# MLP with two of three blocks of the down projection in 16-bit pairs, and its LayerNorm rearranged

**Profiler page.** The page is one execution under the profiler, slowest core; times in us unless marked ns, Lnnn a source line. Parts: engine busy times, 40 slices in busy tenths (PEclk is TensorE's granted clock), DMA queues, the critical chain, the costliest instruction groups (busy, mean ns, idle before and its releaser), DMA issues.

```text
span 925.1 us, 16757 instructions
## 1 busy us (share of the span) xinstructions
PE 814.5 (88%) x5274; PEld 593.0 (64%) x5274; DVE 644.4 (70%) x1758; ACT 532.3 (58%) x1037; POOL 468.6 (51%) x803
## 2 busy tenths in 40 slices
PE   1379999999999879999558999799979999969997
PEld 1268888887888756777444565455645555547776
DVE  1457877877878437777457778868887776637775
ACT  2225434434434236777426788768858777737775
POOL 0366666666675402221332588568748866742221
PEclk9859999999999999999656799989989999979999
DMA  8312112112112000000000000000000000001111
GB/s 218 94 27 53 27 27 53 27 27 52 27 27 52 14 1 1 0 0 0 2 7 1 1 1 7 1 1 1 8 1 1 8 1 1 1 1 31 50 49 54
DMA packets 57734, 22.02 MB, mean 24 GB/s; under 512 B 20960, under 2 KB 57312, under 8 KB 57664
## 3 DMA queue, kind: packets, MB, share of 16 engines
q1 hardware_dynamic: 57664, 21.13, 9.0%
HBM read 11.49 MB, written 9.63 MB: 23 GB/s over the span
## 4 chain that ended last, share of the span: by engine, by line
PE 56%; POOL 12%; issue 11%; DVE 10%; DMA 6%; ACT 1%; SPq 0%; POOLq 0%; DVEq 0%; ACTq 0%
PE bank L1618 9%; PE bank L1680 6%; PE bank L1707 5%; POOL leafV L547 4%; PE bank L1598 4%; PE bank L1597 4%; POOL leaf_tmp L543 4%; PE bank L1684 3%; PE bank L1799 2%; PE bank L1721 2%; PE bank L1694 2%; PE bank L1693 2%; DMA ff<-R_dram 2%; PE bank L1715 2%; DMA leafV<-LT_dram 2%
## 5 line engine op out<-in xcount | busy, mean ns | idle before, releaser
L1306 DVE SCALAR_TENSOR_TENSOR arena<-bank,convw_sb,arena 128x510 f32<-128x510 f32 (+2 forms) x192 | 142.6, 745 | 34.7 <-ACT arena L824 30.0
L523 POOL TENSOR_TENSOR var_eps<-mv,eps_cols 128x4 f32<-128x4 f32 x66 | 13.9, 210 | 275.2 <-DVE mv L928 164.7
L600 POOL TENSOR_TENSOR arena<-arena 128x768 f32<-128x768 f32 x64 | 114.9, 1815 | 23.1 <-ACT arena L851 18.1
L1618 PEld LDWEIGHTS bank<-downT,ff 128*128 128x128 f32 x768 | 89.6, 192 | 8.7 <-DVE ff L1127 6.3
L1618 PE MATMUL bank<-downT,ff 128*128 128x128 f32 x768 | 91.3, 276 | 2.3 <-DVE ff L1127 2.3
L793 ACT ACTIVATE ff<-bank 128x512 f32<-128x512 f32 x96 | 56.8, 592 | 56.7 <-PE bank L1598 56.5
L1680 PE MATMUL bank<-xnT,win_sb 128*128 128x512 f32 x128 | 74.5, 668 | 4.2 <-DVE arena L1306 4.2
L845 ACT ACTIVATE arena<-bank 128x384 f32<-128x384 f32 x128 | 60.2, 489 | 30.3 <-PE bank L1696 29.9
L706 ACT ACTIVATE xn<-x_all,shift,rstd 128x128 f32<-128x128 f32 x136 | 55.6, 480 | 36.7 <-DVE shift L949 36.7
L543 POOL TENSOR_TENSOR leaf_tmp<-leafV 32x14 f32<-32x14 f32 (+6 forms) x224 | 55.8, 249 | 32.2 <-DMA leafV<-LT_dram 17.0
L713 ACT ACTIVATE ff<-bank 128x256 f32<-128x256 f32 (+2 forms) x80 | 33.9, 424 | 65.6 <-PE bank L1442 36.7
(11 more groups left out here) (191 smaller groups left out, 2060.8 us busy)
## 6 DMA issues: line engine op xcount, KB each, us to landing
LT_dram<-arena SPq DMA_DIRECT2D x16, 256.0 KB, 2.4
ff<-R_dram SPq DMA_DIRECT2D x16, 256.0 KB, 2.9
out<-x_all SPq DMA_DIRECT2D x8, 512.0 KB, 3.2
x_all<-in_L_attn_a_x SPq DMA_DIRECT2D x7, 512.0 KB, 7.0
tab<-in_tables SPq DMA_DIRECT2D x1, 513.0 KB, 5.2
x_all<-in_L_attn_a_x SPq DMA_DIRECT2D x2, 256.0 KB, 3.0
R_dram<-tab SPq DMA_DIRECT2D x2, 256.0 KB, 2.7
leafV<-LT_dram SPq DMA_DIRECT2D x16, 32.0 KB, 2.7
```

The lines of the kernel that those rows point to most:

```text
L600: nc.gpsimd.tensor_tensor(score[h], cb[g % 2], hgam[h], ALU.mult).then_inc(score_done, 1)
L1306: nc.vector.scalar_tensor_tensor(acc_of[:, :, s:SEQ], src_of[:, :, 0:SEQ - s], convw_sb[:, r, TAPS - 1 - s:TAPS - s], acc_of[:, :, s:SEQ], ...
L1618: last = mm(to, hidT[u][:, j, cols(t)], downT[:, j, :], start=(j == 0), stop=(j == FF_BLOCKS - 1))
```

**Starting point.**

| | before |
|---|---|
| time, median of 3 (lowest to highest) | 926.3 us (925.82 to 930.01) |
| profiled execution: its own time, its span | 926.93 us, 925.1 us |
| TensorE busy (share of the span) | 814.5 us (88%) |
| VectorE busy | 644.4 us (70%) |
| ScalarE busy | 532.3 us (58%) |
| GpSimd busy | 468.6 us (51%) |
| mean granted TensorE clock | 0.935 |
| chain that ended last | TensorE 56%, GpSimd 12%, issue 11%, VectorE 10%, DMA 6% |

**Task.**

```python
def _L0_ffn_ref(x, w_gate, w_up, w_down):        # HIDDEN = 384, DIM = 128, weights are int32 in -127..127
    wg, wu, wd = (_dequant(w, x.dtype) for w in (w_gate, w_up, w_down))   # w * (1 / 127)
    gate = jnp.einsum('bsd,hd->bsh', x, wg)
    up = jnp.einsum('bsd,hd->bsh', x, wu)
    h = jax.nn.silu(gate) * up
    return jnp.einsum('bsh,dh->bsd', h, wd)

x = x + attention(_layernorm(x))       # delta-rule attention over 256 tokens of each sequence
x = x + _L0_ffn_ref(_layernorm(x), w_gate, w_up, w_down)
x = x + state_space(_layernorm(x))     # gated state-space layer with a causal convolution
x = x + _L0_ffn_ref(_layernorm(x), w_gate, w_up, w_down)
return x                               # x is (32, 256, 128) float32; _layernorm has no weights, eps 1e-5
```

**Modification.**

- Two of the three hidden blocks of a group are split into a high 16-bit half `hh` (a conversion by ScalarE) and a low half `hl` (a subtraction by GpSimd). The down projection of these two blocks is two 16-bit matmuls each, with 16-bit weights `down16`; the third block stays in float32.
- The statistics, the reciprocal standard deviation and the shift of both groups of a pair are held in shared tiles of 8 columns; GpSimd computes one power and VectorE one shift for a pair.
- ScalarE normalises tiles 0 and 1 of a group, GpSimd tiles 2 and 3.
- For all pairs but the first of a stage, the low half of x is formed from the PSUM bank that holds the transposed tokens, not from their copy in SBUF.
- The loops over the pairs of ScalarE and VectorE are unrolled; TensorE keeps its loop.
- The first statistics of a stage, now of both groups of the pair, stand ahead of the first `low_x`.

```diff
@@ -35,6 +35,8 @@
 FF_BLOCKS = HIDDEN // P
+SPLIT_BLOCKS = 2
+ACT_TILES = 2
 CONV_BLOCKS = (INNER + 2 * STATE) // P
...
@@ -129,7 +131,7 @@
         downT = sb("downT", [P, FF_BLOCKS, DIM])
-        gate16, up16 = sb("gate16", [P, HIDDEN], f16), sb("up16", [P, HIDDEN], f16)
+        gate16, up16, down16 = (sb(n, [P, HIDDEN], f16) for n in ("gate16", "up16", "down16"))
         wmax, wmin, widest, widest_all = (sb(n, [P, 1]) for n in ("wmax", "wmin", "widest", "widest_all"))
@@ -140,6 +142,8 @@
         shift = [sb(f"shift{u}", [P, GROUP_TILES]) for u in U]
+        pair_mv, pair_var = sb("pair_mv", [P, STREAMS * GROUP_TILES, 2]), sb("pair_var", [P, STREAMS * GROUP_TILES])
+        pair_rstd, pair_shift = ([sb(f"{n}{k}", [P, STREAMS * GROUP_TILES]) for k in range(2)] for n in ("pair_rstd", "pair_shift"))
         xn = [sb(f"xn{u}", [P, GROUP]) for u in U]
@@ -150,6 +154,8 @@
         arena = [sb(f"arena{u}", [P, ARENA]) for u in U]
+
+        hh, hl = ([arena[u][:, k * GROUP:(k + 1) * GROUP].bitcast(f16) for u in U] for k in range(2))
...
@@ -581,9 +594,40 @@
             def ffn(run):
+
+                def pair_ln(p):
+
+                    n = pair_n(run, p)
+                    pool.wait_ge(mv_done, done(n + 1))
+                    nc.gpsimd.tensor_tensor(pair_var[:, :], pair_mv[:, :, 1], eps_cols[:, :], ALU.add).then_inc(var_done, STREAMS)
+                    pool.wait_ge(var_done, done(n + 1))
+                    pool.wait_ge(xn_done, done(n - 3))
+                    nc.gpsimd.tensor_tensor(pair_rstd[p % 2][:, :], pair_var[:, :], half_neg[:, :], ALU.pow).then_inc(rstd_done, STREAMS)
+
+                def normalise_rest(p, u):
+
+                    n = pair_n(run, p)
+                    pool.wait_ge(shift_done, done(n + 1))
+                    pool.wait_ge(tr_done, done(n + u - 2))
+                    for t in range(ACT_TILES, GROUP_TILES):
+                        at = u * GROUP_TILES + t
+                        last = nc.gpsimd.tensor_scalar(xn[u][:, cols(t)], tile_at(p, u, t), pair_rstd[p % 2][:, at:at + 1],
+                                                       pair_shift[p % 2][:, at:at + 1], ALU.mult, ALU.add)
+                    last.then_inc(xn_rest[u], 1)
+
+                def low_hidden(i, u, j):
+
+                    pool.wait_ge(hh_done[u], nth(SPLIT_BLOCKS * (i + PAIRS * run) + j + 1))
+                    nc.gpsimd.tensor_tensor(of_block(hl[u], j), hidT[u][:, j, :], of_block(hh[u], j), ALU.subtract).then_inc(hl_done[u], 1)
+
+                pair_ln(1)
                 for i in range(PAIRS):
                     for u in U:
-                        ln_rstd((2 * run + 1) * PAIRS + i + 1, u)
+                        normalise_rest(i + 1, u)
+                        for j in range(SPLIT_BLOCKS):
+                            low_hidden(i, u, j)
+                    if i + 2 <= PAIRS:
+                        pair_ln(i + 2)
...
@@ -761,7 +796,7 @@
                         nc.scalar.activation(dst, begin_bank[n][:, 0:HIDDEN], ACT.Copy).then_inc(ffT_done, 1)
-                    for n, dst in enumerate((gate16[:, :], up16[:, :])):
+                    for n, dst in enumerate((gate16[:, :], up16[:, :], down16[:, :])):
                         nc.scalar.activation(dst, begin_bank[n][:, 0:HIDDEN], ACT.Copy).then_inc(ffT_done, 1)
@@ -770,6 +805,17 @@
             def ffn(run):
+                def normalise(p, u):
+
+                    n = pair_n(run, p)
+                    act.wait_ge(shift_done, done(n + 1))
+                    act.wait_ge(tr_done, done(n + u - 2))
+                    for t in range(ACT_TILES):
+                        at = u * GROUP_TILES + t
+                        last = nc.scalar.activation(xn[u][:, cols(t)], tile_at(p, u, t), ACT.Identity,
+                                                    scale=pair_rstd[p % 2][:, at:at + 1], bias=pair_shift[p % 2][:, at:at + 1])
+                    last.then_inc(xn_done, 1)
+
                 def high_x(k, i, u):
@@ -780,7 +826,7 @@
                     feature_major(k, u, 0)
-                    if u == 0 or not (isinstance(i, int) and i == PAIRS - 1):
+                    if i + 1 < PAIRS:
                         high_x(k, i + 1, u)
@@ -793,17 +839,23 @@
+                    def high_hidden(j):
+                        act.wait_ge(hid_done[u], nth(n + j + 1))
+                        nc.scalar.activation(of_block(hh[u], j), hidT[u][:, j, :], ACT.Copy).then_inc(hh_done[u], 1)
+
                     gate(0)
...
                     gate(1)
-                    normalise((2 * run + 1) * PAIRS + i + 1, u, (i + 1) % PAIRS)
+                    high_hidden(0)
+                    normalise(i + 1, u)
+                    high_hidden(1)
                     gate(2)
...
                 ffn_half(0, 0, None)
-                with act.Fori(0, PAIRS - 1) as i:
+                for i in range(PAIRS - 1):
                     ffn_half(1, i, i)
...
@@ -1104,10 +1137,30 @@
+                def pair_stats(p, u):
+
+                    n = pair_n(run, p) + u
+                    dve.wait_ge(x_done, done(n - GROUPS))
+                    for t in range(GROUP_TILES):
+                        last = nc.vector.bn_stats(stats[u][:, t, :], tile_at(p, u, t))
+                    last.then_inc(stats_done, 1)
+                    dve.wait_ge(stats_done, done(n))
+                    nc.vector.memset(carrier[u][:, :], 0.0)
+                    for t in range(GROUP_TILES):
+                        last = nc.vector.bn_aggr(pair_mv[:, u * GROUP_TILES + t, :], stats[u][:, t, :])
+                    last.then_inc(mv_done, 1)
+
+                def pair_shifts(p):
+
+                    dve.wait_ge(rstd_done, done(pair_n(run, p) + 1))
+                    nc.vector.scalar_tensor_tensor(pair_shift[p % 2][:, :], pair_mv[:, :, 0], -1.0, pair_rstd[p % 2][:, :],
+                                                   ALU.mult, ALU.mult).then_inc(shift_done, STREAMS)
+
                 def low_x(i, u):
                     dve.wait_ge(xh_done[u], x_parts(run, i, u))
-                    nc.vector.tensor_tensor(xl[u][:, :], xnT[u][:, :], xh[u][:, :], ALU.subtract).then_inc(xl_done[u], 1)
+                    full = xnT[u] if i == 0 else bank[u][0]
+                    nc.vector.tensor_tensor(xl[u][:, :], full[:, :], xh[u][:, :], ALU.subtract).then_inc(xl_done[u], 1)
@@ -1116,8 +1169,6 @@
-                    nxt = (i + 1) % PAIRS
-                    k = phase * PAIRS + i + 1
                     n = FF_BLOCKS * (i + PAIRS * run)
@@ -1129,27 +1180,22 @@
                     if u == 0:
+                        pair_shifts(i + 1)
                         low_x(i, 1)
-                    else:
+                    elif i + 1 < PAIRS:
                         low_x(i + 1, 0)
                     hidden(1)
-                    if u == 0:
-                        stats_of(k, 1, nxt, PAIRS - 1)
-                    elif not (isinstance(i, int) and i == PAIRS - 1):
-                        stats_of(k + 1, 0, (i + 2) % PAIRS, PAIRS - 1)
+                    if i + 2 <= PAIRS:
+                        pair_stats(i + 2, u)
                     if prev is not None:
                         add_residual(1 - u, prev)
-                    if u == 0:
-                        shift_of(k, 1)
-                    elif not (isinstance(i, int) and i == PAIRS - 1):
-                        shift_of(k + 1, 0)
                     hidden(2)
+                for u in U:
+                    pair_stats(1, u)
                 low_x(0, 0)
-                stats_of(phase * PAIRS + 1, 0, 1, PAIRS - 1)
-                shift_of(phase * PAIRS + 1, 0)
                 ffn_half(0, 0, None)
-                with dve.Fori(0, PAIRS - 1) as i:
+                for i in range(PAIRS - 1):
                     ffn_half(1, i, i)
@@ -1612,10 +1658,15 @@
                     pe.wait_ge(hid_done[u], nth(FF_BLOCKS * (i + PAIRS * run + 1)))
+                    pe.wait_ge(hl_done[u], nth(SPLIT_BLOCKS * (i + PAIRS * run + 1)))
                     for t in range(GROUP_TILES):
                         for j in range(FF_BLOCKS):
-                            last = mm(to, hidT[u][:, j, cols(t)], downT[:, j, :], start=(j == 0), stop=(j == FF_BLOCKS - 1))
+                            if exact16 and j < SPLIT_BLOCKS:
+                                mm(to, of_block(hh[u], j)[:, cols(t)], down16[:, cols(j)], start=(j == 0), stop=False)
+                                mm(to, of_block(hl[u], j)[:, cols(t)], down16[:, cols(j)], start=False, stop=False)
+                            else:
+                                last = mm(to, hidT[u][:, j, cols(t)], downT[:, j, :], start=(j == 0), stop=(j == FF_BLOCKS - 1))
                     last.then_inc(down_mm, 1)
@@ -1626,6 +1677,7 @@
                     pe.wait_ge(hid_done[u], nth(FF_BLOCKS * (i + PAIRS * run) + 2))
+                    pe.wait_ge(xn_rest[u], nth(i + PAIRS * run + 1))
                     transposes(phase * PAIRS + i + 1, u, 0)
...
```

(30 more changed lines are left out.)

**Forecast.** TensorE sets the pace before; after, four engines stand nearly level in a ring of 10 to 10.6 us a pair. At 5.25 us a half, 14 us gained less some 2 us given back: 914 us, range 902 to 928.

**Outcome.** The edit saved 1.5% of the run time.

| | before | after |
|---|---|---|
| time, median | 928.15 us (4 runs, 925.82 to 931.66) | 915.55 us (4 runs, 907.89 to 917.09) |
| ratio after / before | | 0.9849, 95% interval 0.9809 to 0.989 |
| profiled execution: time, span | 926.93, 925.1 us | 914.96, 913.2 us |
| busy: TensorE, VectorE, ScalarE, GpSimd | 814.5, 644.4, 532.3, 468.6 us | 799.1, 639.1, 538.3, 562.0 us |

The kernel is 1.5% faster. Ratios are taken from fast runs alone; the one profiled run of the kernel with its down projection put back to float32 (939.15 us) was a slow one, so only the length of its steady half is read from it.

The account below looks back on a forecast made before the run.

Parts of the forecast that it names:

- the mechanism: MLP stages: TensorE sets the pace; sixteen down-projection instructions of a half become 16-bit ones, so a half gets shorter.
- Second condition: MLP half: ScalarE gives up two tiles of normalisation (0.85 us), takes two conversions at 0.63 us, going to 4.8 us.
- what TensorE saves: Down projection: sixteen 16-bit instructions at 0.065 us instead of 0.118 save 0.85 us a half, leaving TensorE 4.85 us.
- The ring: MLP pair: hidden block, high half, low half, power, shift, low x, hidden block; 10 to 10.6 us for two halves.
- the gain of a half: MLP half: expected to fall from 5.70 to 5.25 us, 0.45 us each, times 31 gives 14 us.
- What is given back: MLP stages: both groups' statistics before first low x, third weight conversion, low half before last down projection; some 2 us.
- The third weight conversion: One added conversion of weights, counted within the some 2 us given back; no size of its own.
- The rival of contention: MLP ring: GpSimd beside VectorE slows both, ring 11.6 us a pair, then 930 us; chance of slower 0.11.
- The other half of that rival: Down projection: 16-bit instructions cost as much as those they replace; part of the 930 us case, slower 0.11.

**Why the prediction was right, and which of its steps were off.**

The forecast was 914 us, from 926.3; the measured ratio is 0.9849 (0.9809 to 0.989), 915.55 against 928.15 us. The direction and the mechanism were right; that the number fits so closely is in part luck, as the last paragraph shows.

**Main cause.** TensorE was busy without a break in the steady stretch of the MLPs (49.00 of 49 us), and the change takes work from it. The down projection of a group, as two 16-bit matmuls for two of its three hidden blocks, fell from 2.68 to 2.00 us. One half of a pair (one group of 512 tokens through TensorE's list) fell from 5.70 to 5.03 us where TensorE sets it. With the down projection put back to float32, and all else of the change kept, a half took 5.71 us and the kernel 1.0028 (0.9996 to 1.006) of the time before. The 16-bit instructions are the gain; LayerNorm, the shared normalisation and the unrolled loops give none by themselves.

**Second condition, as forecast.** The prediction had ScalarE give up two tiles of normalisation against its new conversions, and come to 4.8 us for a half. The trace has 43.61 of 49 us, 4.5 us of a half of 5.08. GpSimd and VectorE, put at 4.5 us each, needed 4.2 and 4.3 us. With all four tiles back on ScalarE the half was 5.64 us, TensorE waited for the normalised tiles, and the time was 1.0028 (0.9988 to 1.0068) of before: all of the gain gone.

**Term mis-sized: what TensorE saves.** The prediction read the down projection as 2.84 us and 0.118 us for each instruction, took 0.065 us for a 16-bit one, and had TensorE save 0.85 us. The 2.84 us are the length of the record, with the end of the last matmul in the pipeline; from its start to the next instruction's start it is 2.68 us, 0.111 us each. The 16-bit instruction was cheaper than taken, 0.055 us. But a float32 matmul of two instructions among them costs 0.28 us, where it cost 0.22: its second instruction comes 0.165 us behind the first, not 0.11. With two float32 blocks side by side, so that this happens twice in a half and not four times, TensorE's half fell by 0.11 us. Together 0.67 us is saved, not 0.85.

**The ring: there, but shorter than forecast.** The prediction counted 10 to 10.6 us for a round through the other engines (hidden block, high half, low half, power, shift and low x) in two halves, and let it set the pace with TensorE 0.4 us a half below it. The pair took 10.17 us, within 0.11 us of TensorE's own 10.06, so in the changed kernel the two are nearly level. That the ring exists is shown by one cut: with TensorE taken down to 4.92 us a half the pair hardly changed (15 halves took 76.2 and 76.4 us in the two MLPs, 76.3 and 76.9 without that); moving VectorE's shift behind its low x, so that VectorE doesn't wait for the power, then cut the pair by 0.10 to 0.13 us. The power of 8 columns took 1.64 us (1.02 for 4), near the 1.8 us that the prediction allowed. The half came to 5.08 us on average in the first MLP and 5.12 in the second. The forecast was 5.25 us, near the upper end of its own 5.0 to 5.3, so the gain of a half, put at 0.45 us, was 0.61 us on average in the steady halves.

**What is given back, near the forecast in sum, by other terms.** The prediction took some 2 us off for the stages' starts and ends. Up to its first transposes each MLP took longer, by 2.0 and 2.2 us, 1.73 us of each being the second group's statistics ahead of the first low x. The first half behind them gave 0.9 and 0.7 us of it back, as it fell by 1.5 and 1.3 us and not by 0.6: the 0.56 us that TensorE had waited there for VectorE's hidden block in the first MLP (0.67 in the second) were gone. The ends gave 0.7 us each instead of costing. In all about 1.3 us was given back. The third weight conversion, also counted in the forecast's 2 us, was not measured by itself. Putting the first low x back in front moved the wait rather than removing it: the first gate projection came 1.7 us sooner and the transposes then waited 2.12 us for GpSimd; the time did not fall.

**The rival of contention fell.** GpSimd now works beside VectorE for four times as long (40.07 of 49 us, 9.84 before), and VectorE's hidden block takes 682 ns, 687 before. The other half of that rival, 16-bit instructions as dear as those they replace, fell with the 0.055 us against 0.111. The Trainium skill, "SBUF — State Buffer", section "Who interferes with whom", states that a VectorE operation with two SBUF inputs contends with a GpSimd operation that reads SBUF, as the two share a port that only one can hold. VectorE's hidden block and residual read one input from PSUM before and after, and low x was changed to do so: 687 ns, 692 before. That this is the reason for the absence of a slowdown was not tested.

**The sum, and the luck in it.** The MLPs gave 16.9 us in the profiled execution: some 18 us by 30 halves, less the 1.3 us given back. Against that the forecast of -12.3 us is 5 us short, and nearly all of it is the gain of a half, 14 us where 18 came. It met the medians' -12.6 us since in the profiled execution 5.1 us went into the attention and the state-space layer, which the change leaves alone but for one conversion of weights; the state-space layer alone varied by 8.6 us over seven profiled executions. In a second series of six runs against 17 of the kernel before, the ratio was 0.9818 (0.9796 to 0.984), 17 us, which is what the MLPs gave.

**What to carry to other kernels.**

Where one engine has no idle time, price what is taken from it by start-to-start distances, not by record lengths, and then count the ring through the other engines: here the pair took 10.17 us and TensorE needed 10.06 of them, and the one further cut of TensorE alone that was tried brought nothing. Work that is moved off the limiting engine must be paid for by the receivers: the 16-bit pairs without GpSimd's share were worth 0.06 us of 5.70. A rearranged list that suits the steady loop can cost at its start (2.0 and 2.2 us here up to the first transposes), as the filling of the pipeline is a chain of its own; moving one item forward there only moved the wait. And where layers that the change leaves alone vary by more than a forecast's error, a median that meets it says little about its terms: add up the changed stretches of the trace by themselves.

**What was not expected of the hardware.**

- Sixteen-bit matmuls of 128 columns, each with its own weight load of 98 ns, follow each other at 0.055 us, so the loads are fully hidden. Where a float32 matmul of 128 columns stands behind them, its second instruction comes 0.165 us behind its first, against 0.11 us in a run of float32 matmuls and behind 16-bit ones of 512 columns. The mechanism of this was not tested.
- GpSimd's power takes 1.02 us for 128x4 and 1.64 us for 128x8, so one call for two groups costs 0.4 us less than two. In the kernel before, VectorE's waits for the power were 0.8 us each, one for a group; in the changed one they are 0.9 us, one for a pair.
- VectorE forms low x from PSUM in 687 ns and from SBUF in 692 ns.
